# The fourth P V slot moved behind the V projection, the maxima's rows built at a step's end, seven pairs laid in every step

**Trace summary.** One profiled execution on the slowest core, in us unless ns is written; L12 is line 12 of the kernel. 1 busy time (PEld: TensorE's weight loads), 2 busy tenths in 40 slices (PEclk: granted clock), 3 DMA queues, 4 the chain that ended last, 5 costly groups with the idle time before them and its releaser, 6 DMA issues.

```text
span 526.7 us, 17483 instructions; the slowest of 8 cores (519.8 to 526.7 us)
## 1 busy us (share of the span) xinstructions
PE 494.8 (94%) x7559; PEld 367.0 (70%) x7559; DVE 369.7 (70%) x469; ACT 375.0 (71%) x505; POOL 305.8 (58%) x266
## 2 busy tenths in 40 slices
PE   2989999999999999999999999999999889989986
PEld 1336777777767776777777767777777678868856
DVE  4895777778777877787777777777777754655433
ACT  3757878777877777777777787778777778734930
POOL 0705767667676766666666676667667777830000
PEclk9998999999999999999999999999999999997978
DMA  8783000000100010001000000000000000000000
GB/s 228 250 292 110 2 26 8 2 13 2 31 2 11 4 33 1 12 2 33 1 2 11 13 3 2 12 2 2 2 12 2 2 3 2 3 1 1 2 0 7
DMA packets 6126, 15.20 MB, mean 29 GB/s; under 512 B 914, under 2 KB 3490, under 8 KB 5794
## 3 DMA queue, kind: packets, MB, share of 16 engines
q1 hardware_dynamic: 6050, 14.09, 8.6%
HBM read 14.02 MB, written 0.07 MB: 27 GB/s over the span
## 4 chain that ended last, share of the span: by engine, by line
PE 66%; DVE 23%; ACT 6%; issue 3%; DMA 1%; POOL 0%; SPq 0%; ACTq 0%; DVEq 0%
PE ps L490 16%; PE ps L444 11%; PE ps L455 7%; DVE v_sb L1084 6%; DVE m_part L1065 6%; PE ps L507 5%; PE ps L511 4%; PE ps L509 4%; PE ps L470 4%; ACT v_sb L841 3%; DVE ps L1105 3%; PE ps L526 2%; DVE k_lo L1058 2%; PE ps L433 2%; ACT p_hi L876 2%
## 5 line engine op out<-in xcount | busy, mean ns | idle before, releaser
L1318 POOL TENSOR_TENSOR p_lo<-p_raw,p_hi 128x512 f16<-128x512 f32 x247 | 291.5, 1201 | 145.1 <-ACT p_hi L876 145.1
L1065 DVE TENSOR_REDUCE m_part<-ps 128x2 f32<-128x1024 f32 x128 | 155.6, 1223 | 65.7 <-PE ps L455 65.7
L861 ACT ACTIVATE p_raw<-ps 128x1024 f32<-128x1024 f32 x128 | 131.6, 1028 | 38.0 <-issue 33.0
L876 ACT ACTIVATE p_hi<-ps 128x1024 f16<-128x1024 f32 x128 | 130.5, 1019 | 0.0
L507 PEld LDWEIGHTS ps<-v_sb,p_hi 128*128 128x128 f16 x1024 | 93.0, 98 | 15.4 <-issue 13.2
L507 PE MATMUL ps<-v_sb,p_hi 128*128 128x65 f16 x1024 | 100.8, 193 | 0.6 <-POOL p_lo L1318 0.5
L509 PE MATMUL ps<-v_sb,p_hi 128*128 128x64 f16 x1024 | 100.3, 192 | 0.0
L511 PE MATMUL ps<-v_sb,p_lo 128*128 128x65 f16 x1024 | 100.1, 194 | 0.0
L509 PEld LDWEIGHTS ps<-v_sb,p_hi 128*128 128x128 f16 x1024 | 93.9, 97 | 0.1
L511 PEld LDWEIGHTS ps<-v_sb,p_lo 128*128 128x128 f16 x1024 | 93.9, 97 | 0.0
L444 PE MATMUL ps<-wv_hi,ctx_hi 128*128 128x128 f16 x512 | 89.1, 219 | 0.0
(11 more groups left out here) (172 smaller groups left out, 768.8 us busy)
## 6 DMA issues: line engine op xcount, KB each, us to landing
stage<-in_ctx SPq DMA_DIRECT2D x8, 512.0 KB, 10.6
stage<-in_w SPq DMA_DIRECT2D x2, 2048.0 KB, 12.1
wqk_raw<-in_wqk SPq DMA_DIRECT2D x8, 256.0 KB, 4.4
wv_raw<-in_wv SPq DMA_DIRECT2D x8, 128.0 KB, 3.2
wo_raw<-in_wo SPq DMA_DIRECT2D x8, 128.0 KB, 2.1
aqk_T<-in_aqk SPq DMA_DIRECT2D x1, 512.0 KB, 14.4
avo_T<-in_avo SPq DMA_DIRECT2D x1, 512.0 KB, 15.7
x_sb<-in_x SPq DMA_DIRECT2D x1, 256.0 KB, 3.5
```

The source lines that it names most:

```text
L861: copy(p_raw[:, s:s + 2, :, :].rearrange("p k h q -> p h k q"), ps[:, first:first + 2, :].rearrange("p h (k q) -> p h k q", k=2), ACT.Exp, ...
L876: copy(p_hi[:, s:s + 2, :, :].rearrange("p k h q -> p h k q"), ps[:, first:first + 2, :].rearrange("p h (k q) -> p h k q", k=2), ACT.Exp, ...
L1065: nc.vector.tensor_reduce(m_part[:, j, t, :], ps[:, bank:bank + 2, :], AX.X, ALU.max) \
L1318: nc.gpsimd.tensor_tensor(p_lo[:, s % NP, :, :].rearrange("p h q -> p (h q)"), p_raw[:, s % NX, :, :].rearrange("p h q -> p (h q)"), p_hi[ ...
```

**Starting point.**

- median of 3 runs: 527.79 us (525.88 to 543.71)
- the profiled execution's own time: 528.45 us
- span of its slowest core (4): 526.7 us; all cores 519.8 to 526.7 us
- PE busy: 494.8 us, 94%
- VectorE (DVE), ScalarE (ACT), GpSimd (POOL) busy: 369.7, 375.0, 305.8 us
- chain that ended last: PE 66%, DVE 23%, ACT 6%, issue 3%
- of it DVE v_sb L1084, DVE m_part L1065, DVE ps L1105: 6%, 6%, 3%
- a lay (L1105), mean of 42: 1218 ns
- a bias (L470): two matmuls of 512 columns: median 376 ns each
- first maxima of a step to the next step's, about: 53 us; last step 423 to 461 us of the span

**Task.**

```python
q = (query @ w_q).reshape(B, Q, HEADS, HEAD_DIM).transpose(0, 2, 1, 3)
k = (key @ w_k).reshape(B, Kl, HEADS, HEAD_DIM).transpose(0, 2, 1, 3)
v = (value @ w_v).reshape(B, Kl, HEADS, HEAD_DIM).transpose(0, 2, 1, 3)
scores = jnp.einsum('bhqd,bhkd->bhqk', q, k) * scale
attn = jax.nn.softmax(scores, axis=-1)
out = jnp.einsum('bhqk,bhkd->bhqd', attn, v)
out = out.transpose(0, 2, 1, 3).reshape(B, Q, HEADS * HEAD_DIM)
return out @ w_o
```

**Modification.** In all steps but the last, and but for the last period of a step, three P V slots run ahead of the V projection and the fourth behind it. The rows of minus the maximum for `minus_max` come from `rows_of_max`, two 128-row matmuls against a matrix that is nonzero only in the head's own half, at the end of the step before; ScalarE copies them there. The maxima of a step's first period are issued before its biases. Pair 2 is laid as well, and all seven even pairs from 2 on also in the last step. On VectorE, taking, normalising and splitting of other operands move behind `take_v` in their period, and normalising one period later. Some small works move to other periods. `early = 4 if q == PERIODS - 1 else 3` keeps the old order in the last period.

```diff
@@ -60,8 +60,8 @@
 LAST_V = (5, 6)
 AHEAD = 2
 
-OT_IN, Y_IN, SPLIT_V_IN, SPLIT_K_IN, Q_IN = 1, 2, 3, 2, 5
-FILLED, TAIL_FILLED = 4, 10
+OT_IN, Y_IN, SPLIT_V_IN, SPLIT_K_IN, Q_IN = 2, 3, 3, 1, 5
+FILLED, TAIL_FILLED = 7, 13
 LOW_BY_DVE = (3,)
 EXPERTS_IN = (6, 3)
 
@@ -123,6 +123,7 @@
         q_max = sb("q_max", [P, 2, TQ], FP16)
         minus_max = sb("minus_max", [P, 2, TQ])
         by_max = sb("by_max", [P, P], FP16)
+        of_head = sb("of_head", [P, 2, P], FP16)
         v_sb = sb("v_sb", [P, NV, CS, 2, OW], FP16)
         p_raw = sb("p_raw", [P, NX, 2, TQ])
         p_hi = sb("p_hi", [P, NP, 2, TQ], FP16)
@@ -322,10 +323,10 @@
         def raw_chunk(j):
             return ctx_raw[j // (KCH // 2)][:, j % (KCH // 2), :, :]
 
-        LAID = tuple(range(4, PAIRS, 2))
+        LAID = tuple(range(2, PAIRS, 2))
 
         def laid(n, pair):
-            return n < STEPS - 1 and pair in LAID
+            return pair in LAID
 
         def low_by_dve(g):
             return g >= (STEPS - 1) * SLOTS and (g % 4 in LOW_BY_DVE or g == STEPS * SLOTS - 3)
@@ -477,10 +478,8 @@
 
                 if laid(n, pair):
                     pe.wait_ge(s_laid, n * len(LAID) + LAID.index(pair) + 1)
-                elif pair > 1:
+                else:
                     bias(n, pair)
-                elif pair == 1:
-                    pe.wait_ge(s_rows, n + 1)
                 banks = SCORE_BANKS[pair % 2]
                 for k in range(2):
                     s = 2 * pair + k
@@ -497,6 +496,8 @@
                 wait_low(pe, g)
                 if s == 0:
                     at_least(pe, s_or, n)
+                if g == 0:
+                    pe.wait_ge(s_rows, 1)
                 if s % CS == 0:
                     pe.wait_ge(s_vl, n * KCH + s // CS + 1)
                 for h in range(2):
@@ -512,9 +513,9 @@
                                        start=False, stop=(s == SLOTS - 1), skip_group_check=True)
                 mm.then_inc(s_pv, 1)
 
-            def pv_before(n, q):
-
-                for s in range(4):
+            def pv_before(n, q, slots=range(4)):
+
+                for s in slots:
                     g = (n * PERIODS + q - 1) * 4 + s
                     if g >= 0:
                         pv(g)
@@ -545,6 +546,14 @@
                     mm = pe.matmul(ps[:, bank, t * TQ:(t + 1) * TQ], o_turn[:, t * P:(t + 1) * P],
                                    wo_raw[:, n % 2, :], start=True, stop=True)
                 mm.then_inc(s_yx, 1)
+
+            def rows_of_max(n, bank):
+
+                pe.wait_ge(s_mr, n + 1)
+                for h in range(2):
+                    mm = pe.matmul(ps[:, bank, h * TQ:(h + 1) * TQ], of_head[:, h, :], q_max[:, n % 2, :],
+                                   start=True, stop=True)
+                mm.then_inc(s_bias, 1)
 
             def begin(n):
 
@@ -562,18 +571,16 @@
                 at_least(pe, s_vl, n * KCH + q)
                 if q == 0:
                     pe.wait_ge(s_red, (n + 1) * NU)
-                    pe.wait_ge(s_mr, n + 1)
+                    at_least(pe, s_rows, n and n + 1)
                 if q == OT_IN + 1:
                     at_least(pe, s_te, n)
                 if q == Y_IN + 1:
                     at_least(pe, s_ya, n)
                 if q == Q_IN + 1 and n + 2 < STEPS:
                     pe.wait_ge(s_ql, n + 3)
+                maxima(2 * q, n + 1, MX)
                 if q == 0:
                     begin(n)
-                    bias(n, 1).then_inc(s_bias, 1)
-                    bias(n, 0)
-                maxima(2 * q, n + 1, MX)
                 scores(n, 2 * q)
                 scores(n, 2 * q + 1)
                 pe.wait_ge(s_red, (n + 1) * NU + 2 * q + 1)
@@ -587,7 +594,8 @@
 
                         pe.wait_ge(s_kl, 1)
                         project_k(1, 1, PV)
-                    pv_before(n, q)
+                    early = 4 if q == PERIODS - 1 else 3
+                    pv_before(n, q, range(early))
 
                     pe.wait_ge(s_red, (n + 1) * NU + 2 * q + 2)
                     if q == OT_IN and n > 0:
@@ -599,6 +607,9 @@
                     if q == PERIODS - 1:
                         max_rows(n + 1)
                     project_v(q, n, MX)
+                    if q == PERIODS - 1:
+                        rows_of_max(n + 1, SIDE)
+                    pv_before(n, q, range(early, 4))
                     if c < STEPS * KCH:
 
                         pe.wait_ge(s_kl, c - KCH)
@@ -607,9 +618,8 @@
             def last_step(n):
                 for q in range(PERIODS):
                     if q == 0:
+                        pe.wait_ge(s_rows, n + 1)
                         begin(n)
-                        bias(n, 1).then_inc(s_bias, 1)
-                        bias(n, 0)
                     scores(n, 2 * q)
                     scores(n, 2 * q + 1)
 
@@ -650,6 +660,7 @@
                     at_least(pe, s_red, 2 * j + t - 1)
                     maxima(2 * j + t, 0, FIRST_MAX[t])
             max_rows(0)
+            rows_of_max(0, ACC)
             for n in range(STEPS - 1):
                 step(n)
             last_step(STEPS - 1)
@@ -862,11 +873,10 @@
                      ps[:, first:first + 2, :].rearrange("p h (k q) -> p h k q", k=2),
                      ACT.Exp, scale=XSCALE).then_inc(s_exp, 2)
 
-            def take_rows(n):
+            def take_rows(n, bank):
                 act.wait_ge(s_bias, n + 1)
                 at_least(act, s_laid, n * len(LAID))
-                first = SCORE_BANKS[1][0]
-                copy(minus_max[:, :, :], ps[:, first:first + 2, 0:TQ], ACT.Copy).then_inc(s_rows, 1)
+                copy(minus_max[:, :, :].rearrange("p h q -> p (h q)"), ps[:, bank, :], ACT.Copy).then_inc(s_rows, 1)
 
             def high_parts(n, pair):
                 done = n * PAIRS + pair
@@ -880,8 +890,6 @@
             def step(n):
                 last = n == STEPS - 1
                 for q in range(PERIODS):
-                    if q == 0:
-                        take_rows(n)
                     exponentials(n, 2 * q)
                     high_parts(n, 2 * q)
                     if (n, q) == (0, 0):
@@ -901,6 +909,8 @@
                         split_experts(n)
                     if not last:
                         take_v(q, n, MX)
+                    if q == PERIODS - 1 and n + 1 < STEPS:
+                        take_rows(n + 1, SIDE)
                     high_parts(n, 2 * q + 1)
                     c = (n + 1) * KCH + q + AHEAD
                     if c < STEPS * KCH:
@@ -938,6 +948,7 @@
             take_k(0, 1, PV)
             take_q(1, FIRST_Q[1])
             take_max(0)
+            take_rows(0, ACC)
             for n in range(STEPS):
                 step(n)
             load_table(2, ACT.Sqrt)
@@ -1141,17 +1152,10 @@
                         take_v(q, n, LAST_V[q % 2])
                     if laid(n, 2 * q + 2):
                         lay(n, 2 * q + 2)
-                    if q == 0 and n > 0:
-                        take_output(n - 1)
-                        normalise(n - 1)
                     if q == Y_IN + last and n > 0:
                         add_output(n - 1, SIDE)
                     if q == Q_IN and n + 2 < STEPS:
                         take_q(n + 2, SIDE)
-                    if q == SPLIT_V_IN + 1 and n + 1 < STEPS:
-                        split_v(n + 1)
-                    if q == SPLIT_K_IN + 1 and n + 2 < STEPS:
-                        split_k(n + 2)
                     if q == EXPERTS_IN[last] + 1:
                         split_experts(n)
                     for s in range(4 * q, 4 * q + 4):
@@ -1159,6 +1163,14 @@
                             low_p(n, s)
                     if not last:
                         take_v(q, n, MX)
+                    if q == 0 and n > 0:
+                        take_output(n - 1)
+                    if q == 1 and n > 0:
+                        normalise(n - 1)
+                    if q == SPLIT_V_IN + 1 and n + 1 < STEPS:
+                        split_v(n + 1)
+                    if q == SPLIT_K_IN + 1 and n + 2 < STEPS:
+                        split_k(n + 2)
 
             def split_context(j):
                 high_done(dve, j)
@@ -1303,7 +1315,8 @@
                     nc.gpsimd.memset(to, value).then_inc(s_fill, 1)
                     pool.wait_ge(s_fill, count + i + 1)
 
-            fill(0, (one_row[:, :], 1.0), (ones_b[:, :], 1.0), (v_sb[:, :, :, :, 2 * XD:OW], WS), (by_max[:, :], MS))
+            fill(0, (one_row[:, :], 1.0), (ones_b[:, :], 1.0), (v_sb[:, :, :, :, 2 * XD:OW], WS), (by_max[:, :], MS), (of_head[:, :, :], 0.0),
+                 *((of_head[MINE[h], h, :], MS) for h in range(2)))
             for j in LOW_BY_POOL:
                 high_done(pool, j)
                 nc.gpsimd.tensor_tensor(ctx_lo[:, j, :, :], raw_chunk(j), ctx_hi[:, j, :, :], ALU.subtract) \
```

**Outcome.** Run time went up by 1.2%.

The changed kernel took 533.22 us (532.52 to 533.35), beside 527.02 us for the kernel before; the ratio is 1.0122, with a 95% interval of [1.0096, 1.0149]. That is 1% slower, and clear of the noise.

A forecast was written before the change was run, and what follows sets the result against it. The pace was taken as set less by TensorE's work than by the bank pair maxima and V share. 527.8 - 2 - 4.5 - 0.9 + 4.5 + 1 + 6 = 531.9, shaded to 531 us, range 521 to 537.

The forecast's parts named there:

- VectorE's new order: Normalising behind V's read delays the next first reduction, costing 4.5 us over 6 steps; the two splits cost about 1 us.
- The last step: Lays wait behind both reads of V, so scores start later: about 0.9 us a period, 6 us lost in seven periods.
- The P V slot behind V: A 0.36 us slot fills the idle time before the first maxima; V starts 0.04 us sooner, gaining 2 us over 55 periods.
- The step's start: Maxima ahead of biases gain 0.7 us, 0.25 goes back, pair 2 saves 0.2: 0.65 per step, 4.5 us in seven.
- the last step's start: At the start of the last step, a further gain of about 0.9 us.

**Why the prediction came out where it did.**

The forecast was 531 us, slightly slower, from 521 to 537; it took 533.22 against 527.02, 1.0122 of before. The side was right, and so was the largest cost. Two steps on the way were wrong: the slot was taken as 2 us of gain where it cost 5.4 us, and VectorE's new order as 5.5 us of cost where none shows. These errors of 7.4 and 5.5 us have opposite signs and mostly cancelled, so that the total came close is in good part luck.

**The last step: right, and half of the loss.** It was argued that in the last step VectorE reads V twice and only then lays the next pair, so the scores that used to follow at once must wait, 0.9 us a period and 6 us in all. The period went from 4.92 to 5.79 us, 7 x 0.875 = 6.1 us, with scores loaded 0.04 us behind the lay. (The forecast's own times, scores possible at 433.82 instead of 432.78, give 1.04 us a period; it took 0.9 without saying why.) With biases by matmuls put back in that step alone, its period was 4.96 us and the attention ended 5.6 us sooner.

**The P V slot behind V: wrong in sign.** It was taken that the weight loads of the first maxima, which idle 30.8 / 49 = 0.63 us each, idle 0.5 us more than usual, so that the slot of 0.36 us would fit into this hole and V's start 0.04 us sooner would be pure gain, 2 us. That V can't start much sooner was right: it waits for the second reduction, 0.24 us in the changed kernel. The size of the hole was wrong, as the usual idle time at this place is 0.42 us and not 0.13. Of 0.61 us only 0.19 was waiting; 0.42 us of idle time stays between the last K matmul's load and the load of the maxima also when the read of V is over (ended at 307.66, load at 307.89). The slot overfilled the hole by 0.36 - 0.19 = 0.17 us, V's sooner start gave some 0.06 back, a plain period went from 6.45 to 6.56 us, and this cost 5.4 us: with all four slots ahead of V again, and nothing else changed, the attention ended 5.4 us sooner. With only half a slot behind V the period was 6.39 us, less than the 6.45 with none. The Trainium skill, page "TensorE: Matmul & The Clock Gate", section "Step-by-step: what each phase is for", has weight loads pulled ahead of running matmuls when their row groups don't conflict or they go to the background buffer. The K projection's own loads agree with it: from the second on they come 0.22 us apart, each as the matmul before it starts (load at 307.37, matmul at 307.36), while that matmul shows 0.38 us. The 64-row load of the maxima behind them came only 0.31 us after the start of the last K matmul (307.58), 0.52 us after the last K load; no run here shows why.

**The step's start: right in a step, half of it before the last.** Issuing the maxima ahead of the biases, building the rows a step earlier and laying pair 2 were priced at 0.7 - 0.25 + 0.2 = 0.65 us a step. With the slot and the biases of the last step put back as they were, a step took 54.51 us against 55.17, 0.66 us less, and its parts are those of the price: the period up to the first reduction is 0.68 us shorter (7.66 to 6.98, its wait went from 1.20 to 0.52), the first period 0.24 us longer (6.43 to 6.67), and periods 1 to 3 together 0.22 us shorter. At the last step's start 0.9 us was forecast; from the last reduction to the first V it took 7.99 us instead of 8.47, so 0.5.

**VectorE's new order: wrong, it cost nothing.** Normalising behind V's read was priced at 0.75 us in six steps and the splits at 1 us together, 5.5 us in sum. The price took the 1.15 us that o_norm (the product that normalises the output) showed before. In its new place it took 0.42 us, and a reciprocal, 0.42 us and their starts fit in the 0.66 us (0.49 where the slot is put back) that pass from V's read to the next reduction; with slot and biases put back, the period with normalising took 6.45 us, no more than a plain one. What changed for o_norm was its neighbour: before, it started while GpSimd's subtractions ran (263.46, they from 262.06 to 264.33), now just ahead of them (272.80, GpSimd's next at 272.94, after 1.17 us of idle). The splits of K's and V's weights went from 0.67 to 0.42 us. In the kernel with the biases put back in the last step the same o_norm took 0.42 us in six steps and 1.17 in the last, where GpSimd's subtractions were running as it started. One case doesn't fit by this view: in the last step of the kernel before it took 0.42 us (426.75, core 0) though GpSimd's three subtractions are shown from 424.58 to 428.19. So that the neighbour is the cause is argued and not shown; no run changed it alone. The Trainium skill, page "SBUF — State Buffer", section "Who interferes with whom", says that a VectorE instruction with two inputs in SBUF contends with a GpSimd instruction that reads SBUF. The 1.15 against 0.42 us of this one instruction, with both inputs in SBUF, agree.

**The cause of the measured time, then.** The kernel took 533.22 us against 527.02, and its attention ended 7.2 us later. This is the sum of two losses and one gain: lays in the last step (+6.1 us by its periods, 5.6 by taking them back), the slot behind V (+5.4 by taking it back), and what is left of the change, the steps' starts above all (-3.9 us with both losses taken back, of it 0.66 in each of steps 1 to 5): 5.6 + 5.4 - 3.9 = 7.1. With both losses taken back the kernel took 526.66 us beside 530.73 for the kernel before on that chip, 0.9938 of it [0.9905, 0.9972], and with half a slot behind V besides 521.70 us, 0.9841 [0.9752, 0.9930]. What stays open is the first step, where the cores differ by more than 1 us, and why the granted clock fell in some tails more than in others.

**What to carry to other kernels.**

An idle time of weight loads before a matmul isn't all waiting: subtract what the same pair of instructions shows where nothing is waited for, and size the work that is moved into the hole by the rest. An instruction that was moved runs beside other ones than before: take its undisturbed duration (0.42 us) as one bound and the disturbed (1.15 us) as the other. Work that is taken off the busiest engine (one lay of VectorE, 1.22 us, for two bias matmuls of TensorE) costs where the engine that takes it already stands last in the chain, here behind two reads of V. And where the part behind the changed stage varies by more than the change is worth, compare the stage by its own times.

**What the runs showed of the hardware that was not expected.**

The tail behind the attention took from 60.6 to 69.1 us with the same instructions, by core and kernel. On the core with 69.1 us TensorE was busy 3.97 of 5 us from 470 to 475 and all of 475 to 480, at the full 2.4 GHz, and at 480 to 485 the granted clock was 0.50, that is 1.2 GHz; from 500 on it was 0.67. On a core of the kernel with biases back in the last step, which first read the last V within 0.4 us of the other and had the same 3.97 of 5 us just before, it stayed 1.00 up to 500, and that tail took 60.6 us. Differences of 8.5 us in the tail hide the 5 us that were asked for: the kernel with all slots ahead of V ended its attention 5.4 us sooner than the changed one and took 533.01 us beside 533.22, on another occasion on which the kernel before took 3.7 us more. The Trainium skill, page "TensorE: Matmul & The Clock Gate", section "What's actually happening", says that the clock gate passes a share of the pulses by how busy TensorE has been. The two cores, equally busy by these windows and with different clocks, show that the busy share of such a stretch alone did not tell them apart here.
